# Five more groups of identity transpositions on TensorE in a decoder layer's first two token tiles

**Profiler page.** One profiled execution on the slowest core, in us unless ns is written; L12 is line 12 of the kernel. 1 busy time (PEld: TensorE's weight loads), 2 busy tenths in 40 slices (PEclk: granted clock), 3 DMA queues, 4 the chain that ended last, 5 costly groups with the idle time before them and its releaser, 6 DMA issues.

```text
span 197.5 us, 4609 instructions
## 1 busy us (share of the span) xinstructions
PE 181.1 (92%) x1643; PEld 123.2 (62%) x1643; DVE 143.2 (73%) x304; ACT 95.5 (48%) x227; POOL 86.6 (44%) x167
## 2 busy tenths in 40 slices
PE   6659999999889999999999878999999999999994
PEld 5435566666547457877669756476676667667543
DVE  2646378787767888889999899977857447573933
ACT  2244678876767467556877563042222242222210
POOL 4534353528753956999799499900000000000000
PEclk9999999999999999999999999999999999999999
DMA  4980000000025039100000004644220055544201
GB/s 121 332 231 27 3 0 7 3 5 3 0 80 139 0 98 284 47 3 2 0 0 3 0 5 161 209 136 146 99 96 10 7 186 184 179 123 130 89 17 53
DMA packets 16981, 15.90 MB, mean 80 GB/s; under 512 B 1840, under 2 KB 12608, under 8 KB 16832
## 3 DMA queue, kind: packets, MB, share of 16 engines
q1 hardware_dynamic: 16672, 15.49, 25.6%
q10 hardware_dynamic: 288, 0.13, 0.2%
HBM read 15.03 MB, written 0.59 MB: 79 GB/s over the span
## 4 chain that ended last, share of the span: by engine, by line
PE 68%; POOL 9%; DVE 6%; ACT 5%; issue 4%; DMA 4%; SPq 2%; POOLq 0%; DVEq 0%; ACTq 0%
PE bank L1735 14%; PE wide L1693 7%; PE wide L1695 7%; PE wide L1694 7%; PE wide L1635 6%; PE bank L1580 4%; DMA beta_col<-in_L_xattn_ln_beta_dram 4%; PE bank L1663 3%; POOL gu_lo L576 3%; PE wide L1595 3%; PE bank L1489 2%; PE bank L1617 2%; PE wide L1522 2%; POOL p L476 2%; PE bank L1481 2%
## 5 line engine op out<-in xcount | busy, mean ns | idle before, releaser
L817 ACT ACTIVATE kbd<-wide 128x512 f32<-128x512 f32 x36 | 21.4, 599 | 53.1 <-DVE p L1254 22.8
L1693 PE MATMUL wide<-x3hi,gu_lo 128*128 128x512 f32 x72 | 39.1, 544 | 0.6 <-POOL gu_lo L576 0.6
L1695 PE MATMUL wide<-x3hi,gu_hi 128*128 128x512 f32 x72 | 28.5, 396 | 0.0
L1694 PE MATMUL wide<-x3lo,gu_hi 128*128 128x512 f32 x72 | 28.4, 395 | 0.0
L1693 PEld LDWEIGHTS wide<-x3hi,gu_lo 128*128 128x128 f32 x72 | 13.6, 189 | 10.0 <-issue 6.7
L1694 PEld LDWEIGHTS wide<-x3lo,gu_hi 128*128 128x128 f32 x72 | 13.6, 189 | 7.5 <-issue 5.7
L1254 DVE TENSOR_TENSOR s<-kbd,wide 128x512 f32<-128x512 f32 x18 | 12.3, 685 | 8.1 <-PE bank L1735 6.1
L1254 DVE TENSOR_TENSOR p<-kbd,wide 128x512 f32<-128x512 f32 x18 | 12.2, 682 | 8.2 <-ACT kbd L817 3.8
L1663 PE MATMUL bank<-vo_fold,p2T 128*128 128x128 f32 x128 | 16.8, 278 | 0.8 <-DVE x L1106 0.5
L476 POOL TENSOR_TENSOR p<-p,rs 128x1024 f32<-128x1024 f32 x8 | 15.2, 1902 | 4.4 <-DVE rs L1100 4.4
L1663 PEld LDWEIGHTS bank<-vo_fold,p2T 128*128 128x128 f32 x128 | 15.4, 192 | 2.3 <-issue 1.6
(11 more groups left out here) (163 smaller groups left out, 376.5 us busy)
## 6 DMA issues: line engine op xcount, KB each, us to landing
wkv_sb<-w_rows SPq DMA_DIRECT2D x32, 256.0 KB, 3.3
wkv_sb<-in_L_xattn_w_kv_dram SPq DMA_DIRECT2D x1, 1024.0 KB, 7.7
kv<-in_L_ffn_gate_w_dram SPq DMA_DIRECT2D x4, 256.0 KB, 4.2
kv<-in_L_ffn_up_w_dram SPq DMA_DIRECT2D x4, 256.0 KB, 4.9
wq_sb<-in_L_xattn_w_q_dram SPq DMA_DIRECT2D x1, 512.0 KB, 5.4
wout_sb<-in_L_xattn_w_out_dram SPq DMA_DIRECT2D x1, 512.0 KB, 6.1
wq_sb<-in_L_ffn_down_w_dram SPq DMA_DIRECT2D x1, 512.0 KB, 3.8
wqT<-in_L_ffn_down_w_dram SPq DMA_DIRECT2D x1, 512.0 KB, 5.2
```

Of the source, the lines that this page charges most:

```text
L817: sc.activation(sil[:, k % 2, :], bank[up_bank(k)], ACT.Silu).then_inc(sil_s, 1)
L1693: pe.matmul(dst, lo, x3hi[:, cols], start=True, stop=False)
L1694: pe.matmul(dst, hi, x3lo[:, cols], start=False, stop=False)
L1695: return pe.matmul(dst, hi, x3hi[:, cols], start=False, stop=True)
```

**Old kernel.**

| What | Value |
|---|---|
| median of 3 runs | 199.09 us (197.62 to 200.49) |
| the profiled execution's own time | 199.62 us |
| its span in the profile | 197.5 us |
| PE busy | 181.1 us (92%), 1643 instructions |
| DVE busy | 143.2 us (73%) |
| ACT busy | 95.5 us (48%) |
| POOL busy | 86.6 us (44%) |
| chain that ended last | PE 68%, POOL 9%, DVE 6%, ACT 5%, issue 4%, DMA 4% |

**Computes.**

```python
# attention in groups of 32 tokens, 16 heads of 8
qkv = jnp.einsum('bglc,cd->bgld', xg, w_qkv)
q, k, v = jnp.split(qkv, 3, axis=-1)
q = rmsnorm(q, ln_w); k = rmsnorm(k, ln_w)
att = softmax(where(causal, einsum('bghqd,bghkd->bghqk', q, k) * scale, -max))
y = einsum('bghqk,bghkd->bghqd', att, v)
# cross attention on 64 context rows, 16 heads of 64; then a mixture of experts
q = (xn @ w_q).reshape(B, SQ, 16, 64); k, v = jnp.split(context @ w_kv, 2, axis=-1)
...
x = x + _L0_attn_ref(_layernorm(x), ...)
x = x + _L0_xattn_ref(_layernorm(x), ctx_1024, ...)
x = x + _L0_ffn_ref(_layernorm(x), ...)     # 16 routed experts (top 4) and 2 shared, width 128
```

**Patch.** Twenty-eight identity transpositions are added to TensorE's list, in groups of 2, 9, 10, 4 and 3. They wait for nothing, write the bank that the first twelve write, and signal nothing.

```diff
             pe.wait_ge(ident_r, 1)
             keep_busy(12)
             transpose_xn(0, 0, T1[:, 0:P])
+            keep_busy(2)
             project_v(0)
             project_qkv(0)
             fold(("ctx", 0))
+            keep_busy(9)
             fold(("wq", 0), halves=(0,))
             fold(("wq", 0), halves=(1,))
+            keep_busy(10)
             transpose_qk(0)
             fold(("wq", 1))
+            keep_busy(4)
             transpose_xn(0, 1, T1[:, 0:P])
+            keep_busy(3)
             project_qkv(1)
             scores1(0)
             project_v(1)
```

**Predicted.** The prediction took TensorE's slow pace and idling in the first 20 us as the limit. A gain of 2.6 us, less about 0.6 and perhaps 0.4 us, leaves 1.6 us at the end: 197.5 us, range 195.3 to 199.8 us.

**After the run.** New time over old: 0.9895, so faster.

| | before | after |
|---|---|---|
| median | 198.99 us (197.47 to 201.96) | 196.58 us (196.15 to 197.34) |
| ratio, 95% interval | | 0.9895 [0.9858, 0.9932] |
| the profiled execution's own time | 199.62 us | 196.25 us |
| its span | 197.5 us | 194.4 us |

The change takes 2.4 us off the median, about 1%, less than 2% but clear of the noise. The ratio leaves out the two executions of the kernel before that lie over 1.5% above its fastest (200.49 and 201.96 us) and compares the means of the others, 198.67 and 196.58 us, so by it the change is worth 2.1 us. The scatter of the kernel before was 4.5 us here, but only 1.3 and 2.2 us when it ran again beside the experiments, so a smaller scatter is not shown as an effect of the change (1.2 us after).

A forecast was written before the change was run, and what follows sets the result against it.

The forecast's parts named there:

- 2.6 us less on TensorE: From 12.7 to 20.6 us the chain's 6.2 us of TensorE work shrinks to 3.6 us at the faster pace.
- 0.6 us held back by ScalarE and GpSimd: In that stretch, their steps between (squares, rms, kv copy) should hold back about 0.6 us of the gain.
- 0.4 us lost in later stages: In the stages behind, TensorE is near full and slack on the other engines eats perhaps 0.4 us more.
- The fast pace would come at 9 to 10 us: At the start, the added transpositions should bring TensorE's faster pace at 9 to 10 us, instead of about 20.5 us.
- Nothing ahead of 12.7 us would be delayed: w_q's fold starts up to 0.8 us late, but transpose_qk has 0.6 us of slack; the chain still starts at 12.7 us.
- The rival of a late rise: No faster pace before transpose_qk: nineteen transpositions take 4.5 us, chain starts 1.2 us later, 200.3 us; no chance of its own.

**Why the prediction was right, and where its steps were off.**

The main cause of the gain is TensorE's pace in the second token tile, from about 13 to 20 us. Before, TensorE idled for 1.35 us and 1.20 us around 8 and 11 us and ran everything up to 20.5 us at half pace: 1.22 us for a 128x256 projection, 2.08 us for four folds of w_kv. With the gaps filled these take 0.70 us and 1.13 us. A kernel with only the groups of nine and ten, the two that fill those gaps, took 196.46 us, against 198.11 us for the kernel before beside it.

- *The gain and its size.* Forecast were 197.5 us, 1.6 us off; measured 196.58 us, 2.4 us off by the medians and 2.1 us by the ratio (0.9895 [0.9858, 0.9932]). The reckoning was 2.6 us less on TensorE, less 0.6 us held back by ScalarE and GpSimd, less 0.4 us lost in later stages. Behind the scaled copy of the turned queries and keys, where the reckoning began, the chain that ended last lost 2.2 us up to the third tile's transposition, near the forecast 2.0 us, and ScalarE and GpSimd are what now limits it: squares 0.64, mean 0.20, power 0.71 and scaling 0.63 us. The term that was mis-sized is the loss of 0.4 us in later stages. In the profiles before and after that transposition comes 3.0 us earlier and the end 3.1 us earlier, and in all eight profiles taken the end comes 176.8 to 177.1 us behind it, so nothing was lost.
- *The size is not settled to a few tenths.* Beside the experiments, where the kernel before took 198.11 and 198.49 us, the gain was 1.65 us with the groups of nine and ten alone and 1.8 us with all but the group of two. The complete change did not run there again. The forecast 1.6 us is near these, and in the profiles 0.78 us of the 3.0 us are a load that landed earlier, with which the forecast did not reckon.
- *The fast pace would come at 9 to 10 us, on account of the groups of nine and ten.* In the profile after it came at about 6.3 us, before either. But that early rise is not what gains: with the group of two alone the pace was already up at 5.75 us in the profile, the granted clock then fell to 0.50 (1.2 GHz) behind 1.59 us of idle, and the kernel took 199.01 us, no better than the 198.49 us before. Without the group of two the rise came at about 10.6 us, while the ten ran, a little later than forecast, and the kernel took 196.70 us. What the prediction missed is that the clock can be up before the gaps and be lost in them, so that the groups also hold it. The page TensorE: Matmul & The Clock Gate of the Trainium skill, in the section What's actually happening, gives the two levels, 1.2 and 2.4 GHz, and says that the moment of the change does not follow the kernel's start and differs from run to run. The traces agree that it differs: with no added transposition ahead of it the first projection took 1.22 us at 6.11 us in the profile before, and 0.70 us at 5.92 us in that of the kernel before with the load of lnw on a semaphore of its own.
- *Nothing ahead of 12.7 us would be delayed.* So it was in the profile after, because the scaled copy behind the turning of queries and keys waits for the load of beta. With the groups of nine and ten alone too that copy waited for beta, until 12.46 us, though TensorE had no idle time left ahead of it. Without the group of two it waited for TensorE instead and started at 12.49 us. The load is issued at 5.63 us and landed at 12.69 us in the profile before and at 11.91 us in the one after; in the others it varied in between and down to 11.77 us, with added work or without. This is not the cause of the gain: with the load out of the path of both kernels they take 198.13 and 195.83 us, 2.3 us apart.
- *Why the added work is cheap.* Nine at the slow pace take 2.13 us, at the fast one 1.15 us. In the profile after, the nine and the ten end before what they precede could start anyway: 0.23 us of idle are left ahead of w_q's fold and 0.46 us ahead of the turning of queries and keys. The rival of a late rise, with a chain that starts 1.2 us later, did not occur. Where the rise came behind the nine, the second projection started 0.5 us later (13.79 against 13.28 us) and the span was 194.9 us against 194.4 us.

**What to carry to other kernels.**

Where an engine's matmuls take twice as long in one stretch as the same shape elsewhere, look at the idle time ahead of that stretch, and price the filling at the slow rate against the slack of the next real instruction. Filling pays by what runs behind it: here the two groups in the longest gaps (nine and ten) had the whole gain, the two groups behind those gaps (four and three) had half of it, and the group of two ahead of them had none. Check also what the chain hangs on next, since the other engines' steps cap the gain.

**What the runs showed of the hardware.**

- The granted clock read 1.00 in the profile before while the projection took 1.22 us at 6 and at 14 us, the same 1.22 us as where another profile reads 0.50. The reading is then no proof of pace; it told the level only in the profiles where the clock had been up and fell again (0.50 from 10 to 18 us). The duration of a repeated shape is the safer sign.
- An early rise that is lost again is worth nothing. Of the 36 executions of the kernel before that ran beside the experiments, 12 have a mean granted clock of 0.972 to 0.974, the value of the two profiles that show the fall. They took 198.02 to 199.67 us; the other 24, at 0.991 or more, took 197.43 to 199.15 us, so the early rise did not make them faster. With the group of two alone nine of ten executions read 0.983 or less. In the four kernels that hold the groups of nine and ten, all 26 read 0.991 or more.
- Transpositions of the identity raise the clock and hold it: with 9 of them, 4 real ones and 10 more in a row, 2.13 us for nine became 1.33 us for ten. The page TensorE: Matmul & The Clock Gate of the Trainium skill says in its Part 4, PE-mode transpose, that the full clock doesn't engage for that mode; this trace differs (0.235 us each became 0.13 us, in a stretch of nothing but transpositions), and the measurement decides here.
- With seven transpositions added behind 12 us, and the idle stretches of 0.85 us and 1.20 us at 8 to 11 us left as they were, the rise came at about 14 us in the profile, against 20.5 us in that of the kernel before. Half of the gain came with it: 197.27 us against 198.11 us.
